# Late loads of image 1 from GpSimd's queue, remade orders on all engines, 20 adding DMAs

**Profiler page.** One profiled execution on the slowest core, in us unless ns is written; L12 is line 12 of the kernel. 1 busy time (PEld: TensorE's weight loads), 2 busy tenths in 40 slices (PEclk: granted clock), 3 DMA queues, 4 the chain that ended last, 5 costly groups with the idle time before them and its releaser, 6 DMA issues.

```text
span 355.4 us, 3687 instructions; the slowest of 8 cores (343.8 to 355.4 us)
## 1 busy us (share of the span) xinstructions
PE 295.3 (83%) x1148; PEld 153.6 (43%) x1148; DVE 283.2 (80%) x552; ACT 235.2 (66%) x364; POOL 24.3 (7%) x33
## 2 busy tenths in 40 slices
PE   0458686407989599999989849999799999999995
PEld 0223232103434244433433313344477777777773
DVE  5788699699999889897969768999967548575753
ACT  4269999799999233378969877899633653453440
POOL 2321000002321000000000000011000000000000
PEclk9996988957999999999999987999899999999999
DMA  7999999975999536788879772399524353544345
GB/s 181 326 331 325 343 317 346 311 234 97 194 194 183 178 118 181 278 226 308 236 256 290 238 276 80 146 249 209 215 105 174 146 236 125 231 179 177 143 180 209
DMA packets 22163, 77.95 MB, mean 219 GB/s; under 512 B 2432, under 2 KB 3456, under 8 KB 22144
## 3 DMA queue, kind: packets, MB, share of 16 engines
q1 hardware_dynamic: 19552, 68.28, 55.1%
q0 software_dynamic: 2592, 9.44, 14.1%
HBM read 34.58 MB, written 33.55 MB: 192 GB/s over the span
## 4 chain that ended last, share of the span: by engine, by line
PE 44%; DVE 25%; DMA 18%; issue 5%; ACT 4%; SPq 2%; DVEq 0%; ACTq 0%
PE mm L475 20%; PE mm L467 18%; DMA out_x<-stage 11%; DMA xs_all<-in_x 7%; PE mm L436 6%; DVE junk_dve L900 4%; DVE bnst L779 4%; DVE xs_all L891 3%; SPq L381 2%; DVE stage L1017 2%; DVE xs_all L885 2%; ACT stage L642 2%; DVE xs_all L840 2%; DVE small_values L733 1%; DVE xs_all L845 1%
## 5 line engine op out<-in xcount | busy, mean ns | idle before, releaser
L436 PE MATMUL mm<-xs_all,lhs 128*128 128x512 f32 x96 | 51.7, 696 | 21.1 <-DVE xs_all L845 15.5
L779 DVE BATCH_NORM_STATS2 bnst<-xs_all 128x6 f32<-128x512 f32 x100 | 62.1, 680 | 7.4 <-DMA xs_all<-in_x 7.4
L642 ACT ACTIVATE stage<-mm,small_values 128x1024 f32<-128x1024 f32 x32 | 35.3, 1108 | 44.7 <-DMA out_x<-stage 19.4
L467 PE MATMUL mm<-xs_all,lhs 64*128 64x512 f32 x256 | 61.8, 615 | 2.1 <-ACT stage L642 2.1
L633 ACT ACTIVATE parts<-xs_all 128x1024 fp32r<-128x1024 f32 x32 | 32.4, 1050 | 36.8 <-PE mm L467 36.7
L995 DVE TENSOR_TENSOR parts<-xs_all,parts 128x1024 fp32r<-128x1024 f32 x32 | 38.5, 1220 | 20.6 <-ACT parts L633 20.6
L1017 DVE TENSOR_SCALAR stage<-mm,small_values 128x1024 f32<-128x1024 f32 x32 | 40.8, 1281 | 13.3 <-PE mm L475 6.3
L467 PE MATMUL mm<-parts 64*128 64x512 f32 x384 | 50.4, 409 | 0.0
L475 PE MATMUL mm<-parts 128*128 128x512 f32 x192 | 48.5, 401 | 0.0
L612 ACT ACTIVATE junk<-xs_all 128x1024 fp8e4<-128x1024 f32 x42 | 44.1, 1050 | 3.5 <-DVE xs_all L891 1.5
L590 ACT ACTIVATE silu<-xs_all,small_values 128x1024 f32<-128x1024 f32 x34 | 41.8, 1231 | 5.5 <-DVE small_values L827 2.8
(11 more groups left out here) (118 smaller groups left out, 283.6 us busy)
## 6 DMA issues: line engine op xcount, KB each, us to landing
out_x<-stage SPq DMA_DIRECT2D x64, 512.0 KB, 2.8
xs_all<-in_x SPq DMA_DIRECT2D x58, 512.0 KB, 12.6
xs_all<-silu POOLq DMA_DIRECT2D x15, 512.0 KB, 5.3
last_c<-in_x SPq DMA_DIRECT2D x6, 512.0 KB, 19.3
last_c<-silu POOLq DMA_DIRECT2D x3, 512.0 KB, 6.0
stage<-in_P_t SPq DMA_DIRECT2D x1, 256.0 KB, 19.4
stage<-in_mask_t SPq DMA_DIRECT2D x1, 256.0 KB, 16.7
stage<-in_eye_t SPq DMA_DIRECT2D x1, 256.0 KB, 16.2
```

Source lines behind the costliest of these rows:

```text
L436: last = pe.matmul(conv_bank(pb), tap_matrix(tap), cpad[:, pb * BROWS + dy:pb * BROWS + dy + BROWS, dx:dx + QW], start=tap == 0, stop=tap ...
L467: last = pe.matmul(buffer[:, a * HALF:(a + 1) * HALF], lhs_of[lanes, 1 + i, m * P:(m + 1) * P], chunk[lanes, :], start=first and i == 0, s ...
L642: act.activation(stage[:, at % STAGES, :], mm[at % RING][:, :], ACT.Identity, bias=bias[:, n, e % 2:e % 2 + 1]).then_inc(emptied_act, 1)
L779: last = dve.bn_stats(bnst[:, bn_at[part] + 2 * q + h, :], chunk_of(part, n, q)[:, h * HALF:(h + 1) * HALF])
```

**Starting point.**

| | before |
|---|---|
| median of 3 runs | 357.38 us (356.49 to 361.36) |
| profiled execution, its own time | 357.19 us |
| span of its slowest core (core 4) | 355.4 us |
| spans of the eight cores | 343.8 to 355.4 us |
| granted TensorE clock, by core | 0.941 to 0.965 |
| TensorE matmul busy | 295.3 us (83%) |
| VectorE busy | 283.2 us (80%) |
| ScalarE busy | 235.2 us (66%) |
| GpSimd busy | 24.3 us (7%) |
| q1, the queue of all loads and stores | 68.28 MB, 55.1% of 16 engines' span |
| q0, GpSimd's queue | 9.44 MB, 14.1% |

**Computes.**

```python
# layer 0: 64 channels get haar -> depthwise conv -> inverse haar; 192 pass
y = concatenate([p_ll, p_lh, p_hl, p_hh, xp], axis=1)
return silu(y * scale + shift)
...
W = softplus(P) * mask + EPS * eye
return einsum('oi,bihw->bohw', W, x)
...
x = x + _L0_conv_ref(_gn(x), ...)
x = x + _L1_conv_ref(_gn(x), P, mask, eye)
```

**Change tried.** The last 19 loads of image 1 move from SyncE's list, where they stood between stores, to GpSimd's list; they keep their slots and their gates on `mm_done`. SyncE takes its steps from a new list `SP_ORDER`, in which the first loads come in another order, and from `store0 2` on it holds stores alone. Two more Haar verticals and two more adds (15 for image 0, 5 for image 1) go from VectorE to GpSimd or its queue. The lists of ScalarE, VectorE, TensorE and GpSimd are all remade. The diff, cut; of the lists of ScalarE and VectorE the parts up to the weights of image 0 and around those of image 1 are shown.

```diff
--- before.py
+++ after.py
@@ -66,17 +66,10 @@
     late = [(D, q) for q in range(AFTER_CONV, POS)] + [(C, k) for k in range(PLACES)]
     d[1] = [SPARE + POS + q for q in range(AFTER_CONV)] + freed[:POS - AFTER_CONV]
     c[1] = freed[POS - AFTER_CONV:len(late)]
...
-    return a, d, c, loads
...
-SLOT_A, SLOT_D, SLOT_C, LOADS_AFTER = slot_tables()
...
-FIRST_LOADS = [(A, 0), (A, 1), (D, 0), (A, 2), (A, 3), (D, 1), (A, 4), (A, 5), (D, 2),
-               (A, 6), (A, 7), (D, 3), (D, 4), (D, 5), (D, 6), (D, 7)]
+    return a, d, c, late
...
+SLOT_A, SLOT_D, SLOT_C, LATE = slot_tables()
...
 ACT_ORDER = steps("""
-    measure_d0 1 0 2 3 4 5 7 6, silu_a0 0 1, exponentials0 0, silu_d0 0, silu_a0 2, silu_d0 6, square_a0 1 0,
-    silu_a0 3, silu_d0 4, silu_a0 4, silu_d0 7, square_d0 4, square_a0 2 4, silu_a0 5 6, square_a0 3, silu_a0 7,
-    silu_d0 5, square_d0 0 6, silu_d0 3, square_a0 6 5, silu_d0 2 1, square_d0 7, silu_c0 0 12 4, square_d0 1,
-    silu_c0 15 10, square_d0 3, silu_c0 14, square_a0 7, silu_c0 6 8 13, square_c0 10, silu_c0 1 9, square_c0 8,
-    silu_c0 3 5, square_c0 12, silu_c0 7, square_c0 13, silu_c0 2 11, square_c0 0 9 7 3 11, empty0 0 1 2 3 4 5,
...
-    square_a1 6 3, empty0 21, square_a1 4, silu_c1 0 8 6 1 3, empty0 23, silu_c1 12 14 11 13 7 15 2, square_c1
-    1, high1 0, square_c1 13, high1 1, silu_c1 10, square_c1 14, silu_c1 5 4, square_c1 8 2, empty0 28,
-    square_c1 7, silu_c1 9, square_c1 5 10 9, high1 2, empty0 30 31, high1 3, empty1 0, high1 4 5 6 7 8 9,
...
+    measure_d0 7 1 4 5 3 2 0 6, silu_a0 0 1, silu_d0 0, silu_a0 2, silu_d0 1 6, silu_a0 3, silu_d0 2 5,
+    square_a0 2, silu_a0 4, exponentials0 0, square_a0 1, silu_d0 7 4, square_a0 4, silu_a0 5, square_a0 0,
+    square_d0 0 2 5, silu_c0 0 1 2 11, square_a0 3, silu_c0 10 7, square_a0 5, silu_c0 3 8, silu_a0 6, square_d0
+    7, silu_a0 7, silu_c0 15, square_d0 4, silu_c0 14, square_a0 7, silu_d0 3, silu_c0 5 12, square_a0 6,
+    silu_c0 9 6, square_c0 10 14, square_d0 1, square_c0 15, silu_c0 4, square_c0 8 5, silu_c0 13, square_c0 9
+    12 6 4 13, empty0 0 1 2, silu_a1 0 1, empty0 3, silu_a1 2, empty0 4 5, silu_a1 3, square_a1 2, empty0 6,
...
+    empty0 17, silu_a1 7, empty0 18, square_d1 2 4 3, square_a1 7 6, empty0 19 20 21, silu_c1 0 7 15 8 14 6 3
+    10, empty0 24, square_c1 0 6, silu_c1 5 13 11, high1 0, empty0 26, silu_c1 9, empty0 27, silu_c1 2,
+    square_c1 7, silu_c1 1, square_c1 13, silu_c1 12 4, square_c1 2, empty0 28, high1 1, empty0 29, square_c1 9
+    4, high1 2, empty0 30, high1 3, empty0 31, high1 4 5 6 7, empty1 4, high1 8 9 10 11, empty1 8, high1 12 13,
...
 """)
...
 DVE_ORDER = steps("""
-    setup0 0, haar0 0, bn_a0 1, haar0 1 2, bn_a0 2 0 4, haar0 3, bn_a0 3 6 7, haar0 4, bn_a0 5, stats0 0, haar0
-    5, scales0 0, haar0 6 7, raw_weights0 0, edges0 0 1, bn_c0 0, stats0 1, bn_c0 1 2, scales0 1, add_a0 0 1,
-    bn_c0 5, add_d0 0, bn_c0 7, add_a0 2, add_d0 6, bn_c0 8, edges0 2, bn_c0 4, add_a0 3, bn_c0 10, add_d0 4,
-    bn_c0 11 12, add_a0 4, edges0 3, bn_c0 6, haar1 0, bn_c0 9, add_a0 5, bn_c0 13, add_a0 6, bn_c0 3 15 14,
-    haar1 1, stats0 2, add_a0 7, haar1 2, scales0 2, add_d0 3 1, haar1 3, square_d0 5, haar1 4, made_weights0 0,
-    square_d0 2, add_c0 12, haar1 5, add_c0 10, haar1 6, keep1 0, stats2_ad0 0, add_c0 8, weights_ad0 0, keep1
-    1, haar1 7, add_c0 5 1, square_c0 14 6 1, add_c0 11, square_c0 5 4 15 2, stats2_c0 0, weights_c0 0, keep1 2,
-    bn_a1 3, keep1 3, bias0 0, bn_a1 1 2 4, bn_d1 0 3 4, bn_a1 5 0 6 7, stats1 0, bn_d1 5 1, scales1 0, bn_d1 2,
...
-    6 12 8 11, add_d1 7, empty0 19, bn_c1 13 14 15, stats1 2, scales1 2, empty0 22, stats2_ad1 0, add_c1 0 8 6 1
-    3, empty0 24, add_c1 12 14, empty0 25, add_c1 11 13, square_c1 3 6, empty0 26 27, low1 0, add_c1 15, low1 1,
-    square_c1 15 11, weights_ad1 0, square_c1 12, empty0 29, add_c1 9, square_c1 0 4, stats2_c1 0, low1 2,
...
+    setup0 0, bn_a0 1 3, haar0 0 1 2, bn_a0 4 0, haar0 3, bn_a0 2 7 5, haar0 4, bn_a0 6, stats0 0, haar0 5,
+    scales0 0, haar0 6, edges0 0, bn_c0 2 8, stats0 1, bn_c0 15, edges0 1, scales0 1, add_a0 0 1, bn_c0 0,
+    add_a0 2, bn_c0 1, add_d0 1, bn_c0 13, haar0 7, bn_c0 4, raw_weights0 0, edges0 2, add_a0 3, bn_c0 10 9,
+    add_a0 4, bn_c0 11 12 14 5 6 7 3, edges0 3, stats0 2, bn_a1 3, scales0 2, haar1 0, add_a0 5, haar1 1, add_c0
+    1, haar1 2, bn_a1 1, add_c0 11, haar1 3, add_c0 10, made_weights0 0, add_c0 8, haar1 4, add_a0 6, square_c0
+    11, add_a0 7, keep1 0, add_c0 15, haar1 5, square_d0 6, haar1 6, square_c0 0, bn_a1 6, add_d0 3, add_c0 12,
+    square_d0 3, haar1 7, add_c0 6, keep1 1, stats2_ad0 0, square_c0 7 3 2, weights_ad0 0, bn_a1 5, square_c0 1,
+    keep1 2, stats2_c0 0, keep1 3, weights_c0 0, bn_a1 7 4, bias0 0, bn_a1 2 0, stats1 0, scales1 0, edges1 0,
...
+    add_d1 4, empty0 16, bn_c1 1 8 7 0, add_a1 6 7, bn_c1 12 9 11 10 13 15 14, stats1 2, scales1 2, empty0 22,
+    stats2_ad1 0, add_c1 0 7 15 8 14, empty0 23, add_c1 3 6, square_c1 14, empty0 25, square_c1 3 15, add_c1 5
+    11, weights_ad1 0, add_c1 2, square_c1 5 11 8, add_c1 12, low1 0, square_c1 12 1 10, low1 1, stats2_c1 0,
+    low1 2, weights_c1 0, low1 3, bias1 0, empty1 0 1, low1 4, empty1 2, low1 5 6, empty1 3, low1 7, empty1 5,
...
 """)
...
 PE_ORDER = steps("""
-    conv0 0, stats0 0, conv0 1, stats0 1, conv0 2 3, stats0 2, conv1 0 1, stats2_ad0 0, conv1 2 3, product_t0 0,
-    stats2_c0 0, product_t0 1, product_c0 0, bias_sums0 0, product_c0 1, result0 2 3 4, product_c0 5, stats1 0,
-    product_t0 5, result0 6 7 8 9, stats1 1, result0 10 11 12 13 14 15 16 17 18 19 20 21, product_t0 22, stats1
-    2, product_c0 22, product_t0 23, product_c0 23, result0 24 25 26 27 28, product_c0 29, stats2_ad1 0,
-    product_t0 29, result0 30 31, product_t1 0, stats2_c1 0, product_t1 1 2, product_c1 0, bias_sums1 0,
-    product_c1 1 2, result1 3 4 5 6 7 8 9 10 11 12 13 14 15 16 17 18 19 20 21 22 23 24 25 26 27 28 29 30 31
+    conv0 0, stats0 0, conv0 1, stats0 1, conv0 2 3, stats0 2, conv1 0 1 2, stats2_ad0 0, conv1 3, product_t0 0,
+    stats2_c0 0, product_t0 1 2, bias_sums0 0, product_c0 0 1 3, stats1 0, product_c0 2 4 5, product_t0 3 4 5,
+    product_c0 6 7, product_t0 6 7 8, stats1 1, product_t0 9, product_c0 8 10 9 11, product_t0 10 11 12,
+    product_c0 13 12 14 15, product_t0 13 14 15 16 17, product_c0 16 17 18 19, product_t0 18 19, product_c0 20,
+    product_t0 21 20, product_c0 21 22, stats1 2, product_t0 22, product_c0 23, product_t0 24 23, product_c0 25
+    24, product_t0 25 26, product_c0 27 28 26, stats2_ad1 0, product_t0 27 28 29, product_c0 30 29, product_t0
+    30, result0 31, product_t1 0, stats2_c1 0, product_t1 1 2, product_c1 0, bias_sums1 0, product_c1 1 2,
+    result1 3, product_t1 4 5, product_c1 4 5 6 7, product_t1 6 8 7 9, product_c1 8 9 10 11, product_t1 10 11 12
+    13, product_c1 12 14 13 15, product_t1 14 15 16 17, product_c1 16 17 18 19, product_t1 18 19 20 21,
+    product_c1 20 21 22 23, product_t1 24 22 23 25, product_c1 24 25 26 27, product_t1 26 27 28 29, product_c1
+    28 29 30 31, product_t1 30 31
 """)
 
 POOL_ORDER = steps("""
-    vertical0 0 1 4 6, copy_d0 7 5 2, copy_c0 0 4 15 14 6 13 9 3 7 2, copy_c1 7 2 10 5 4
+    vertical0 0 1 4 5 6 7, copy_d0 0 6 2 5 7 4, copy_c0 0 2 3 7 14 5 9 4 13, load_d1 5 7 6, load_c1 0 4 3 1 2 5
+    6 8 7 12 11 9 10 13 15 14, copy_c1 10 13 9 1 4
 """)
 
+
+SP_ORDER = steps("""
+    load_a0 2, load_d0 7, load_a0 0 1, load_d0 4, load_a0 3, load_d0 1, load_a0 4 7, load_d0 5, load_a0 5,
+    load_d0 3, load_a0 6, load_d0 2 0 6, load_c0 2 8 15, weights0 0, load_c0 4 1, weights0 2, load_c0 0 10 13 9,
+    weights0 1, load_c0 14 5 11 6 12, load_a1 3, load_c0 7 3, load_a1 4 7 1 0 5 2 6, swap0 0, load_d1 3 2 4,
+    store0 0 1, load_d1 0 1, store0 2 3 4 5 6 7 8 9 10 11 12 13 14 15 16 17 18 19 20 21 22 23 24 25 26 27 28 29
+    30 31, store1 0 1 2 3 4 5 6 7 8 9 10 11 12 13 14 15 16 17 18 19 20 21 22 23 24 25 26 27 28 29 30 31
+""")
...
@@ -378,6 +386,9 @@
         def _(sp):
             def load(part, n, q):
                 first = (0, POS, 2 * POS)[part]
+                if n and part == D and EARLY_D <= q < AFTER_CONV:
+
+                    sp.wait_ge(conv_done, IMAGES * PAIRS)
                 sp.dma_start(chunk_of(part, n, q), x[n, first + q]).then_inc(x_in[n][part][q], 16)
 
             def store(n, e):
@@ -385,34 +396,22 @@
                 at = n * OUTS + e
                 sp.dma_start(out[n, e], stage[:, at % STAGES, :]).then_inc(stored[at % STAGES], 16)
...
+            def swap():
+                sp.wait_ge(weights_made, 1)
+                sp.dma_start(wt[high, 1, :], wt[low, 1, :]).then_inc(weights_swapped, 16)
+                sp.dma_start(wt[low, 2, :], wt[high, 2, :]).then_inc(weights_swapped, 16)
+
...
-            for part, q in FIRST_LOADS:
-                load(part, 0, q)
-            for dst, src in ((P_sb, P_t), (mask_sb, mask_t), (eye_sb, eye_t)):
```

(104 more changed lines are left out.)

**After the run.** Run time went up by 1.9%.

| | before | after |
|---|---|---|
| median time | 357.34 us (356.49 to 361.36) | 364.87 us (363.33 to 365.84) |
| ratio, 95% interval | | 1.019 [1.0148, 1.0233] |
| profiled execution, its own time | 357.19 us | 363.33 us |
| spans of the eight cores | 343.8 to 355.4 us | 356.2 to 361.6 us |
| VectorE busy, slowest core | 283.2 us | 273.6 us |

The change is slower, by 1.9% with an interval that reaches over 2%, and the time lies above the predicted range. All ratios here are of executions in which neither die was slowed; the medians beside them are of all executions. VectorE is 10 us less busy and TensorE 6, yet the kernel is 7.5 us longer: the time is in waits. (The profile before is of core 4, the one after of core 3.)

What follows compares the result with a forecast made beforehand. The prediction took four links as the bound: VectorE and ScalarE statistics, TensorE's float32 products, last late loads to last weights, image 1's products. It summed 357.4 + 2 - 2 - 1 + 0 to 2, about 357; predicted 356.5 us, range 349 to 363.

Steps and rivals of the forecast that it cites:

- plus 2: Before image 0's weights: VectorE drops some 5 us of work but takes in 5.4 of statistics and 1.4 of copies, 2 us more.
- Nearly all of the stores' gain is off the path: ScalarE's 19.4 us of waits for stores: nearly all off the path, as TensorE had no idle time until 190 us.
- The queue move saves 1 to 2 us: Last late loads of image 1: leaving the stores' queue may save 1 to 2 of the 8.66 us.
- TensorE keeps pace up to the last late loads' gate: Image 0's float32 products: TensorE runs flat out, 20 units take about 74 us, and the gate opens near 198 us.
- minus 1.4: After the last load of image 1: VectorE has two squares more and three emptyings fewer, 1.4 us less work.
- about 1 more: After the last load of image 1: ScalarE has about 1 us more work.
- Image 1's product rate stays: Image 1's products, behind its last weights: TensorE stays at 2.97 us a unit to the end.
- loses up to 2 us: Image 1's products: units begun two half-products after their bank's last user may make TensorE wait up to 2 us.
- strongest way to the other side: Early statistics fill VectorE's gaps, C's SiLU of image 0 starts earlier, late loads land sooner, the tail closes gaps: about 348 us.

**Why the prediction was wrong.**

The forecast was 356.5 us, no change. Measured: 364.9 us, ratio 1.019 [1.015, 1.023].

**Main cause.** The changed kernel hands three more adds of image 0's part D to adding DMAs and starts them while the DMA engines are full with loads. The loads fall behind: by 72 us the loads' queue had carried 19.2 MB instead of 22.0 (core 3). VectorE's new list, which does less in that stretch, catches up with them. Between 20 and 83 us it waited 8.2 to 10.8 us for image chunks on the eight cores, where it had waited 0 to 1.8, and the statistics for image 0's last weights reached TensorE at 126.4 us instead of 119.0 (medians of the cores). Both directions were tried. With three adding DMAs given back to VectorE the changed kernel took 358.5 us, 1.002 of before, although VectorE had 3.7 us more to do; the loads' queue had carried 21.7 MB by 72 us, and the weights' statistics came at 119.9. With three adds of the kernel before handed to adding DMAs it took 362.1 us against 358.8, its loads' queue had carried 19.9 MB, and the statistics came at 123.4. Another 6 us of waits for chunks lie before 20 us, ahead of every adding DMA; with three given back they were still there (7.9 us on core 3, all before 45 us) and the weights' statistics came at 119.9 all the same. The load order is a part of the delay: the chunk of image 1 for which VectorE stood waiting until 80.5 us was loaded fifth of its part, and with it second the weights' statistics came at 123.3. The time was then 363.1 us, a ratio of 1.011 [1.006, 1.016], whose interval touches that of the changed kernel. The three-add experiments also move where those SiLU results are buffered; that was not tried apart.

**The step that failed: "plus 2" before image 0's weights.** The forecast summed the work that VectorE's list lost and gained before these weights, came to 2 us more, and took the engine as busy throughout. The sum was too high: VectorE was busy 102.2 us by 126 us, against 104.4 by 119 us (core 3), in good part because its Haar steps took 3.4 us less, where two verticals had been put at 1.3. What moved the mark was idle time, which grew from 14.6 to 23.8 us. (In the changed kernel TensorE's list puts a last pair of the convolution, 9.5 us, between the two statistics of these weights; on four of the eight cores that pair and the first product, and not VectorE, ended last before this mark, by 0.7 us on core 3.) The traffic beside the loads was not priced, though the chain before held a 16.9 us load at its start and the page before showed the DMA engines at nine tenths or more from 9 to 71 us.

**"Nearly all of the stores' gain is off the path": right in sense. The queue move saves 1 to 2 us: it did not.** With the late loads alone moved to GpSimd's queue the time was 1.003 [0.9986, 1.0079] of before, so at most 0.5 us was saved. The Trainium skill, DMA: Bandwidth & Descriptors, section "Issuing engines are not separate DMA queues", says that DMAs started by any engine run on the same 16 engines and interleave; the unchanged time fits that. In the changed kernel ScalarE did not wait less for stores either, 0.64 us for each emptying of its costliest group instead of 0.61.

**TensorE keeps pace up to the last late loads' gate.** It did not. From the weights' statistics to C's statistics of image 1 it took 93.1 us instead of 89.1. In this stage TensorE had waited between 0 and 2.1 us for emptyings of its PSUM buffers on the eight cores and now waited between 1.6 and 6.9. TensorE's timeline in the changed kernel, core 3:

```profile
169.36 1.98 PE L474 MATMUL mm<-xs_all,lhs 128*128 128x512 f32 x4 [1.55 <-DVE stage L1022]
...
186.61 3.40 PE L474 MATMUL mm<-xs_all,lhs 128*128 128x512 f32 x4 [4.52 <-ACT stage L641]
```

Which list makes them stays open. It is not the adding DMAs: with three given back the stage still took 93.1 us, and the median core still ended 3.7 us later than before. With TensorE's old alternating order put back for image 0 the stage took 95.4 us; with the new order alone in the kernel before it took 111. The order of emptyings in the lists of ScalarE and VectorE was not tried by itself. (By the forecast's own row, 198 records in 60 us and 12 a unit, twenty units take 72.7 us and not 74; its sum did not use this.)

**After the last load, "minus 1.4" for VectorE, "about 1 more" for ScalarE.** The forecast took 1 us off the time for this. The stage from C's statistics of image 1 to its last weights' went from 40.7 to 42.0 us, the size named for ScalarE; which engine set it was not tried.

**"Image 1's product rate stays", or loses up to 2 us.** The sign was wrong: the stage behind the last weights took 93.1 us instead of 97.0. The list runs four products of one kind in a row, 5.69 us, where two took 2.97, so each change between kinds saved is worth 2 x 2.97 - 5.69 = 0.25 us. It makes 16 such changes there instead of 30, which comes to 3.5 us; on the three cores whose granted clock was 1.00 in both kernels TensorE's busy time fell from 95.1 us to between 91.8 and 92.2. The Trainium skill, TensorEngine Tiling (Array Packing), section "Key Properties", says that a change of tiling mode drains TensorE. The two kinds are a product on 64 rows and one on 128, and a cost at each change fits that. The bank waits that the forecast feared here came to 0.9 us, on three of the eight cores.

Together: 7.4 + 4.0 + 1.3 - 3.9 = 8.8 us between the medians of the cores; the time of the slowest core rose by 7.5, since the cores before were spread more widely (343.8 to 355.4 us, after 356.2 to 361.6).

**The "strongest way to the other side"**, early statistics that fill VectorE's gaps and late loads that land sooner, had the early part right and its effect wrong: C's statistics of image 0 did come 4.6 us sooner, in a list with fewer adds ahead of them, but VectorE's gaps grew and C's statistics of image 1 came 11.4 us later.

**What to carry to other kernels.**

Where the DMA engines are full, a DMA that saves an engine work is paid for by the loads behind it: price it in loads, and look at whether the engine that is relieved will then stand waiting for just those. An engine's list shortened in a stretch that loads limit only reaches its wait sooner: here 3.7 us less work for VectorE made the kernel before 0.8% slower. Engine lists that are made together have to be judged together: TensorE's new list taken over alone cost 6.5% here.

**What the runs showed of the hardware.**

- An adding DMA from SBUF to SBUF costs more than a load of its size. Up to 80 us on core 3, 23.05 MB of loads took 87.3% of the engines' time, 3.8% a MB; 3.15 MB of adding DMAs in the changed kernel took 19.7%, 6.3% a MB, about 1.7 times as much (by the time of their packets, with the engines full).
- The first float32 product after TensorE's 4.5 us wait took 3.40 us, with a mean granted clock of 0.56; the same product after a wait of 1.55 us took 1.98, at 1.00.
- A change between 64-row and 128-row products cost 0.25 us in float32r (four in a row 5.69 us, two 2.97), and 0.2 us in float32: four halves in a row took 7.06 us, two 3.63 (chain of core 3).
- Moving 19 loads of 512 KB from SyncE's queue to GpSimd's, with the same gates, changed the time by a ratio of 1.003 [0.9986, 1.0079].
